# Loads of x, the natural adjacency and the node weights later and in parts, and products of zeros on TensorE from the start until the first y

## The edit

x is loaded in five parts (graph 0 for the output product, and the graphs of the four v and u products), of which the last three stand behind chunks 11, 21 and 36. The node weights move from behind chunk 6 to behind chunk 9, and adj_nat is loaded by groups of graphs behind chunks 16, 32, 48, 56 and 60 in place of whole behind chunk 12. The v and u products, the bias rows and the preparation of the output weights move to later tiles. TensorE multiplies zeros (bf16, 256 columns) 8 times before the first products and 7 times behind them, in place of 3 times with 512 columns before them.

```diff
--- before.py
+++ after.py
@@ -23,16 +23,18 @@
 DVE_FIRST, ACT_FIRST = (0, 1, 4, 5), (2, 3, 6, 7)
 LATE = 2
 RELU_LEAD = (3, 4, 5, 6, 7, 7)
-WARM_UP = 3
+WARM_FIRST, WARM_NEXT = 8, 7
 DMA = 16
 LN_EPS = 1e-5
 
 GROUPS = ((0, 1), (2, 3), (4, 5), (6,), (7,))
 PARTS = ((1, 3), (3, 5), (5, 7), (7, 8))
-PE_VU, PE_ROWS = (6, 11, 23, 29), 17
-ACT_VU, ACT_ROWS = ((0, 2), (0, 5), (1, 4), (1, 7)), (1, 1)
+PE_VU, PE_ROWS = (8, 29, 52, 84), 21
+ACT_VU, ACT_ROWS = ((0, 4), (1, 7), (3, 3), (5, 3)), (1, 3)
+PACK_CHUNK, X_CHUNK, NAT_CHUNK = 9, (11, 21, 36), (16, 32, 48, 56, 60)
+ADD_EYE = 15
 PE_NODE = (6, 10, 13)
-ACT_BIAS, ACT_PREP, ACT_NODE, ACT_ROOT = (0, 6), (1, 6), (3, 5), 6
+ACT_BIAS, ACT_PREP, ACT_NODE, ACT_ROOT = (0, 6), (2, 1), (3, 5), 6
 DVE_NORM = (29, 30, 30, 31, 31)
 
 
@@ -96,7 +98,7 @@
         quarter_eps = sb("quarter_eps", [N, 1])
         y_out = sb("y_out", [N, 2, 2, F])
         root_in = sb("root_in", [N, 1])
-        zeros = sb("zeros", [H, BANK], BF16)
+        zeros = sb("zeros", [H, 2 * N], BF16)
 
         z_ps = ps("z_ps", [H, Z_RING, TJ, N])
         act_bank = ps("act_bank", [H, BANK])
@@ -108,9 +110,10 @@
         edge_pack_in = sem("edge_pack_in")
         node_pack_in = sem("node_pack_in")
         out_pack_in = sem("out_pack_in")
-        x_in = sem("x_in")
-        adj_nat_in = sem("adj_nat_in")
+        x_in = [sem(f"x_in_{part}") for part in range(len(PARTS))]
+        adj_nat_in = [sem(f"adj_nat_in_{g}") for g in range(len(GROUPS))]
         neg_b_set = sem("neg_b_set")
+        x0_in = sem("x0_in")
         root_in_set = sem("root_in_set")
         zeros_set = sem("zeros_set")
         eps_set = sem("eps_set")
@@ -210,6 +213,14 @@
                 dst = adj_wide[:, t // CHUNK, t % CHUNK].rearrange("p j i -> p (j i)")
                 sp.dma_start(dst, adj_first[t]).then_inc(tile_in[t], DMA)
 
+            def x_part(part):
+                some = slice(*PARTS[part])
+                sp.dma_start(x_sb[:, some], x_ones[:, some]).then_inc(x_in[part], DMA)
+
+            def nat_part(g):
+                some = slice(GROUPS[g][0], GROUPS[g][-1] + 1)
+                sp.dma_start(adj_nat[:, some], adj_n[:, some]).then_inc(adj_nat_in[g], DMA)
+
             def adj_chunk(c):
                 if c >= A_RING:
                     sp.wait_ge(z_free, freed((c - A_RING) * CHUNK + CHUNK - 1, 1))
@@ -226,18 +237,20 @@
 
             sp.dma_start(first_pack[:], pack).then_inc(first_pack_in, DMA)
             sp.dma_start(edge_sb[:], edge_pack).then_inc(edge_pack_in, DMA)
-            for t in range(5):
+            for t in range(FIRST_TILES):
                 first_tile(t)
-            sp.dma_start(x_sb[:], x_ones).then_inc(x_in, DMA)
-            for t in range(5, FIRST_TILES):
-                first_tile(t)
+                if t == 5:
+                    sp.dma_start(x_sb[:, 0:1], x_ones[:, 0:1]).then_inc(x0_in, DMA)
+                    x_part(0)
             for c in range(FIRST_TILES // CHUNK, CHUNKS):
                 adj_chunk(c)
-                if c == 6:
+                if c in X_CHUNK:
+                    x_part(X_CHUNK.index(c) + 1)
+                if c in NAT_CHUNK:
+                    nat_part(NAT_CHUNK.index(c))
+                if c == PACK_CHUNK:
                     sp.dma_start(node_sb[:], node_pack).then_inc(node_pack_in, DMA)
                     sp.dma_start(out_sb[:], out_pack).then_inc(out_pack_in, DMA)
-                if c == 12:
-                    sp.dma_start(adj_nat[:], adj_n).then_inc(adj_nat_in, DMA)
                 if c == 40:
                     store(0)
                 if c == 56:
@@ -272,7 +285,7 @@
                 nc.gpsimd.tensor_tensor(y, each_v, each_u, ALU.add).then_inc(y_sum, 1)
                 if b and p == POOL_REST:
                     rest(b - 1)
-                if pair == PAIRS + 4:
+                if pair == ADD_EYE:
                     pool.wait_ge(out_pack_in, DMA)
                     nc.gpsimd.tensor_tensor(w_out_x, w_out_x, eye, ALU.add).then_inc(eye_added, 1)
             rest(B - 1)
@@ -403,8 +416,8 @@
 
         @block.vector
         def _(dve):
+            nc.vector.memset(zeros[:], 0.0).then_inc(zeros_set, 1)
             nc.vector.memset(root_in[:], 1.0).then_inc(root_in_set, 1)
-            nc.vector.memset(zeros[:], 0.0).then_inc(zeros_set, 1)
             nc.vector.memset(quarter_eps[:], 0.25 * LN_EPS).then_inc(eps_set, 1)
 
             dve.wait_ge(first_saved, 1)
@@ -499,19 +512,18 @@
 
             def vu_products(part):
                 lo, hi = PARTS[part]
-                if part == 0:
-                    pe.wait_ge(x_in, DMA)
-                else:
-                    pe.wait_ge(vu_saved, part)
-                if part == 2:
+                pe.wait_ge(x_in[part], DMA)
+                if part == 1:
                     pe.wait_ge(rows_saved, 1)
+                if part > 1:
+                    pe.wait_ge(norm_step, NORM * (part - 1))
                 for side, w in enumerate((w_v, w_u)):
                     ins = nc.tensor.matmul(node_bank[:, side * 2 * N:(side * 2 + hi - lo) * N], w,
                                            flat(x_sb[:, lo:hi]), start=True, stop=True)
                 ins.then_inc(vu_done, 1)
 
             def bias_rows():
-                pe.wait_ge(vu_saved, 2)
+                pe.wait_ge(vu_saved, 1)
                 pe.wait_ge(node_pack_in, DMA)
                 pe.wait_ge(b_wide_set, 1)
                 nc.tensor.matmul(node_bank[:, 0:H], b_wide[:], w_n1, start=True, stop=True).then_inc(rows_mm, 1)
@@ -547,10 +559,13 @@
                 first, size = GROUPS[g][0], len(GROUPS[g])
                 cols = size * N
                 if layer == 0:
+                    pe.wait_ge(adj_nat_in[g], DMA)
+                    if g == 0:
+                        pe.wait_ge(x0_in, DMA)
+                    if g < LAST:
+                        pe.wait_ge(vu_saved, min(g + 2, len(PARTS)))
                     if g == 0:
                         pe.wait_ge(node_pack_in, DMA)
-                        pe.wait_ge(vu_saved, len(PARTS))
-                        pe.wait_ge(adj_nat_in, DMA)
                     elif g < LAST:
                         pe.wait_ge(norm_step, NORM * g)
                     else:
@@ -578,11 +593,14 @@
                         mm = nc.tensor.matmul(dev_ps(g)[:, k * F:(k + 1) * F], node2[:, k * N:(k + 1) * N], w_out_h, start=False, stop=True)
                     mm.then_inc(node_mm, 1)
 
+            def keep_busy(times):
+                for _ in range(times):
+                    nc.tensor.matmul(rows(z_ps[:, 0, 0:2, :]), zeros[:, 0:H], zeros[:], start=True, stop=True)
+
             pe.wait_ge(zeros_set, 1)
-            for _ in range(WARM_UP):
-                nc.tensor.matmul(z_ps[:, 0, 0:HALF, :].rearrange("p j i -> p (j i)"), zeros[:, 0:H], zeros[:],
-                                 start=True, stop=True)
+            keep_busy(WARM_FIRST)
             first_products()
+            keep_busy(WARM_NEXT)
             pe.wait_ge(edge_pack_in, DMA)
             for b in range(B):
                 for t in range(TILES):
```

## The computation

```python
def gnn(x, adj, ...):                       # x (64, 128, 64), adj (64, 128, 128), float32
    innode  = broadcast x over rows:    (b, i, j, :) = x[b, j]
    outnode = broadcast x over columns: (b, i, j, :) = x[b, i]
    e_in = concatenate([innode, outnode], axis=-1)
    node2edge = relu(e_in @ W_e1 + b_e1)
    edge2edge = relu(node2edge @ W_e2 + b_e2)
    out = einsum('bij,bijh->bjh', adj, edge2edge)
    out = relu(out @ W_n1 + b_n1)
    out = relu(out @ W_n2 + b_n2)
    return concatenate([x, out], axis=-1) @ W_out + b_out

y = layernorm(x + gnn(x, adj, ...))         # over the last axis, eps 1e-5
```

## The kernel as it stood

| | |
|---|---|
| median of 3 executions | 250.6 us (249.18 to 298.75) |
| profiled execution | 251.1 us |
| its span on the slowest core | 249.3 us (cores 246.5 to 249.3) |
| granted clock of TensorE, by core | 0.990 to 0.996 |
| busy: PE, DVE, ACT, POOL | 239.8, 235.3, 235.6, 223.9 us |
| DMA | 68.78 MB, mean 276 GB/s |
| chain that ended last | PE 68%, DMA 14%, DVE 7%, ACT 7% |
| its long DMA piece | adj_wide<-adj_t, from 27.73 us for 32.50 us |
| edge products of TensorE (L534) | 510 recorded passes, two to a half tile |

### One profiled run, no edit

How to read it: one execution, slowest core, us unless ns; L and a number is a source line. 1 busy time by engine, 2 the same in 40 slices (tenths; PEclk the granted TensorE clock), 3 DMA queues, 4 the chain that set the end, 5 groups by cost and what they waited for, 6 DMA issues and landing times.

```text
span 249.3 us, 3846 instructions; the slowest of 8 cores (246.5 to 249.3 us)
## 1 busy us (share of the span) xinstructions
PE 239.8 (96%) x601; PEld 107.9 (43%) x601; DVE 235.3 (94%) x1318; ACT 235.6 (95%) x917; POOL 223.9 (90%) x77
## 2 busy tenths in 40 slices
PE   5999999998999999999999999999999999999972
PEld 2445444442434454444433445444433545444441
DVE  3997989988999999999999999999999999999993
ACT  5899998989899999999999999999999999999992
POOL 2999999999979999999999999999999999997000
PEclk9999999999999999999999999999999999999995
DMA  5999999999999999999999999999999999993000
GB/s 155 299 314 290 273 325 289 221 354 318 290 313 322 304 314 308 330 308 312 329 305 317 268 312 297 322 321 314 313 331 312 304 278 307 331 287 135 4 0 11
DMA packets 11587, 68.78 MB, mean 276 GB/s; under 512 B 2279, under 2 KB 2665, under 8 KB 3882
## 3 DMA queue, kind: packets, MB, share of 16 engines
q1 hardware_dynamic: 11562, 68.53, 90.2%
HBM read 68.26 MB, written 0.26 MB: 275 GB/s over the span
## 4 chain that ended last, share of the span: by engine, by line
PE 68%; DMA 14%; DVE 7%; ACT 7%; SPq 2%; issue 1%; POOL 0%; POOLq 0%
PE z_ps L534 63%; DMA adj_wide<-adj_t 13%; DVE prod L446 4%; ACT y_ring L311 3%; ACT prod L321 3%; DVE z_ps L446 2%; SPq L240 1%; DMA first_pack<-pack 1%; PE node_bank L544 1%; PE node_bank L578 1%; PE node_bank L509 1%; PE node_bank L569 1%; PE node_bank L561 1%; PE node_bank L565 1%; ACT node L351 1%
## 5 line engine op out<-in xcount | busy, mean ns | idle before, releaser
L534 PE MATMUL z_ps<-y_ring,edge_sb 128*128 128x512 f32 x510 | 225.6, 599 | 2.2 <-ACT y_ring L293 1.3
L272 POOL TENSOR_TENSOR y_ring<-vu 128x2048 f32<-128x2048 f32 x56 | 200.1, 3612 | 0.0
L446 DVE SCALAR_TENSOR_TENSOR prod<-z_ps,neg_b_e,adj_wide 128x256 f32<-128x256 f32 x392 | 167.8, 480 | 4.9 <-DMA adj_wide<-adj_t 4.5
L534 PEld LDWEIGHTS z_ps<-y_ring,edge_sb 128*128 128x128 f32 x510 | 93.4, 191 | 122.6 <-issue 66.2
L311 ACT ACTIVATE y_ring<-y_ring 128x2048 f32<-128x2048 f32 x62 | 119.9, 1935 | 0.8 <-POOL y_ring L272 0.6
L321 ACT ACTIVATE prod<-prod 128x128 f32<-128x128 f32 x392 | 108.2, 348 | 5.1 <-DVE z_ps L446 3.1
L321 ACT ACTIVATION_READ_ACCUMULATOR prod<-prod 128x1 f32 x392 | 78.0, 208 | 0.0
L446 DVE SCALAR_TENSOR_TENSOR z_ps<-z_ps,neg_b_e,adj_wide 128x128 f32<-128x128 f32 x240 | 75.0, 355 | 0.0
L446 DVE DVE_READ_ACCUMULATOR z_ps<-z_ps,neg_b_e,adj_wide 128x1 f32 x240 | 34.0, 142 | 0.0
L446 DVE DVE_READ_ACCUMULATOR prod<-z_ps,neg_b_e,adj_wide 128x1 f32 x392 | 32.8, 84 | 0.0
L272 POOL TENSOR_TENSOR y_ring<-first_vu 128x2048 f32<-128x2048 f32 x6 | 21.4, 3607 | 4.2 <-ACT first_vu L369 4.2
(11 more groups left out here) (65 smaller groups left out, 44.0 us busy)
## 6 DMA issues: line engine op xcount, KB each, us to landing
adj_wide<-adj_t SPq DMA_DIRECT2D x60, 1024.0 KB, 33.6
adj_wide<-adj_first SPq DMA_DIRECT2D x8, 512.0 KB, 11.0
adj_nat<-adj_n SPq DMA_DIRECT2D x1, 512.0 KB, 33.6
x_sb<-x_ones SPq DMA_DIRECT2D x1, 260.0 KB
out<-y_out SPq DMA_DIRECT2D x3, 64.0 KB, 32.7
node_sb<-node_pack SPq DMA_DIRECT2D x1, 161.0 KB, 23.1
first_pack<-pack SPq DMA_DIRECT2D x1, 97.5 KB
edge_sb<-edge_pack SPq DMA_DIRECT2D x1, 64.5 KB, 1.9
```

The source lines that it names most:

```text
L272: nc.gpsimd.tensor_tensor(y, each_v, each_u, ALU.add).then_inc(y_sum, 1)
L446: ins = nc.vector.scalar_tensor_tensor(out=prod[:, tile % P_RING, n:last + 1, :] if paired(tile, n) else e, in0=e, scalar=neg_b_e2[:], in1 ...
L534: nc.tensor.matmul(rows(z), w_e2, rows(y), start=True, stop=True).then_inc(z_ready, 1)
```

## Measured

Faster: a run takes 0.66% less time than it did.

The changed kernel took 247.97 us in the median of 6 executions (247.66 to 248.26), the kernel before 250.33 us (median of 6). The ratio is 0.9934 with a 95% interval of 0.9909 to 0.9958: 1.0 to 2.3 us less, and the median is 0.67 us above the 247.3 us of the prediction. The profiled execution took 248.26 us. The ratios here leave out executions in which cores ran at a lower granted clock, or which took over 1.5% more than the shortest of the same kernel (before the change one of six, 298.75 us).

What follows compares the result with a forecast made beforehand. VectorE was taken to set the pace, held up only by 4.5 us of waits for adjacency chunks from the full DMA queue; 3.3 us of these were counted as gone, 250.6 - 3.3 = 247.3 us, range 245.3 to 249.8.

Steps and rivals of the forecast that it cites:

- The step on VectorE as the pace-maker: From 8.94 us to the last tile VectorE waits only for adjacency chunks, 4.5 us in five waits, all before 60.2 us.
- The step on the zeros: In the first 9 us an earlier raised clock gives TensorE some 1.7 us, but alone moves nothing at the end.
- The second half of that step: The zeros keep TensorE, nearly as full as VectorE, from taking the place of the DMA as the limit.
- The term that was mis-sized: Of VectorE's 4.5 us of waits for adjacency chunks before 60.2 us, 3 to 3.5 us go.
- its terms, 2.0, 1 to 2 and 0.5 us: 0.61 MB less before chunk 16, a better rate in 40 to 50 us, and 163 KB of x less before chunk 4.
- a better rate: In 40 to 50 us the DMA queue, slowed by short rows of adj_nat, speeds up: 1 to 2 us more gain.
- The step that the later parts cost nothing: The same bytes come later in five parts, where the queue has gained a lead and VectorE waits for no load.

## Review

### Why the prediction was right in direction and range, and where it was too large

**What the measured gain is.** The main cause is that fewer bytes stand in the one DMA queue in front of the chunks of the adjacency that VectorE waits for in the first 60 us. VectorE, which otherwise works almost without a break, waited for those chunks 3.4 us in the mean of the eight cores before and 1.2 us after, and the median core became 1.95 us shorter (247.7 to 245.75 us). The size fits the bytes: 512 KB of adj_nat (the adjacency in natural layout) and 97 KB of x are 0.61 MB, at 305 to 311 GB/s 2.0 us. The price shows directly where the kernel before loads adj_nat two more times behind the first, 1.05 MB more: the typical core took 3.6 us more (3.4 by the bytes) and the kernel 2.1% more (ratio 1.0162 to 1.0256), mostly in one wait at 60 to 65 us, 2.9 to 5.5 us long on each of the eight cores.

**The step on VectorE as the pace-maker held, with two exceptions.** The prediction said that behind 8.94 us VectorE waits for nothing but adjacency, all before 60.2 us, so that the shorter waits go straight into the time. 2.2 us less of waits and 2.0 us less of span, in the means of the eight cores, bear that out. With half of the adjacency left unloaded (one tile read for two), the changed kernel fell to a ratio of 0.9819 of the original and the kernel before to 0.9838. The exceptions: one of the five waits of the slowest core stands at 64 us (0.4 us), and where the chunks came early, VectorE waited elsewhere. On core 6 of the kernel before it lost 0.8 us to the adjacency but 1.4 us between 10 and 90 us to TensorE's slow start and, most likely, its v and u products, which the change moves to later tiles.

**The step on the zeros held for the end.** The prediction said that they give TensorE 1.7 us and alone move nothing. The products of zeros alone, in the kernel before, gave a ratio of 1.0015 (0.9982 to 1.0049). TensorE's passes came 0.43 us apart in place of 0.86 us from 6 us on where the zeros worked; on the mean of the cores 1.5 passes stayed slow, of 4.0, so TensorE gained about 1.1 us and not 1.7. VectorE began at 8.8 to 9.2 us, no earlier than ever, because it makes the first y until then. The loads and the v and u products moved without the new zeros were faster than the kernel before: 0.9951 (0.9907 to 0.9994). The Trainium skill, TensorE: Matmul & The Clock Gate, Part 1, says that the array's clock runs at half rate, 1.2 GHz, until the engine has been busy, and at 2.4 GHz then. The pace of 0.86 and 0.43 us in these traces agrees, while the granted clock of the windows reads 1.00 in both stretches.

**The second half of that step is shown in part.** The prediction also said that the zeros keep TensorE from taking the place of the DMA as the limit. In the times nothing of that can be seen on top of the deferred loads: the typical core was 0.45 us longer with the zeros on one chip and 0.3 us shorter on another. In the waits it can. Between 10 and 90 us VectorE waits for TensorE 0.2 to 0.5 us on a few cores with the loads deferred and no new zeros, and not at all in the changed kernel, on none of 24 cores in three executions. In the kernel before with half of the adjacency, two cores with six slow passes lost 2 us to such waits and to those behind the v and u products, and two with three or four lost 0.8 us, with spans of 247 and 246 us. So the slow start may be worth about 1 us, but only on a core that does not wait for its loads; four cores of one execution say so, and no run changed the zeros alone with the loads out of the way.

**The term that was mis-sized: how much of the waits goes.** The prediction took 3 to 3.5 of the 4.5 us, although its terms, 2.0, 1 to 2 and 0.5 us, add up to 3.5 to 4.5 us; it counted 3.3 and gave only TensorE as the reason. Measured on the slowest core it is 1.8 us (4.7 to 2.9 us, the first tiles included), in the mean 2.2 us, and in the median of the times 2.4 us, by the ratio 1.0 to 2.3 us. That 247.3 us came within 0.7 us is in part luck, since the following two things were in the term and should not have been.

- It added 1 to 2 us for a better rate, since 40 to 50 us moved 249 GB/s and 50 to 60 us 338, and put that on short rows of adj_nat. The low stretch was on all eight cores (249 to 298 GB/s, then 308 to 345), but adj_nat landed at 54 to 58 us, in the fast stretch. Its rows are 4 KB (8 graphs of 512 bytes side by side in each partition), and the parts of the changed kernel have shorter ones, 1 KB and 512 bytes. With adj_nat loaded three times each further load cost about its bytes. What made 40 to 50 us slow is not known. The rate over 20 to 60 us, mean of the eight cores, did rise on the first chip, from 300 to 313 GB/s (0.54 MB, or 1.7 us), but on the second it was 306 GB/s with the zeros alone, 295 with the deferred loads alone and 306 with the whole change. So a better rate is not shown to come with the change, and how much of the 2.2 us it gave in the profiled execution stays open.
- It took the waits of the slowest core as if each core had them, and as if they were all of the same cause. They are the worst of eight draws: 0.8 to 4.7 us before, 0.2 to 2.9 us after. The queue is still full, and the slowest core after still waits at 24, 28, 72 and 79 us for late chunks. On a chip with more scatter the whole change was not even resolved (0.9975, 0.9944 to 1.0006), while its typical core was 1.25 us shorter. There the changed kernel with half of the adjacency brought its own slowest core from 251.1 to 246.2 us.

**The step that the later parts cost nothing.** The prediction said that they come where the queue has gained a lead and VectorE waits for no load. The queue itself took no longer for them: over the eight cores the queue was busy 88.3 to 90.6% of 16 engines' span before and 86.4 to 89.3% after, for the same 68.53 MB. The Trainium skill, DMA: Bandwidth & Descriptors, Bandwidth, gives the rule "Batch DMAs to ≥1 MiB for ≥75% of peak"; these traces show no loss from parts of 64 and 128 KB between chunks of 1 MB. The lead was not there, though. After the change VectorE waits for chunks at 70 to 89 us on four cores (0.4 to 1.2 us each, 0.3 us in the mean of the eight), where the trace before has no wait from 68 to 160 us. Whether the later parts cause these waits was not tested; with the zeros alone, on another chip, four cores waited there too (0.4 to 1.4 us, at 88 to 96 us). The later v and u product made GpSimd wait 2.5 us up to 28.5 us on the slowest core, which no wait of VectorE answers to.

**What stays open.** The share of adj_nat against x and the node weights: adj_nat alone gave 0.9974 (0.9940 to 1.0008), 0.95 us on the typical core, where the bytes say 1.7 us. In the traces of the two kernels 1.5 us of the waits that went stood behind 50 us, where adj_nat had been, and 0.8 us in front of it. The later v and u products were in every run with the later x, so their own worth was not measured. And why single cores receive late chunks in one execution and not in the next was not tried.

### What to carry to other kernels

When one engine is full from start to end and its only waits are for a full DMA queue, bytes in front of the last such wait cost about their transfer time, and moving them behind it gives about that (3.6 us for 1.05 MB added, 2.0 us of span for 0.61 MB moved). Count bytes over the sustained rate, over several windows and all cores. Do not add a better rate read from one dip before the trace shows that the suspected load was moving in it. Where the metric is the slowest of eight cores, read the waits of all of them, since the slowest core's own are the worst draw and only part of them is the steady cost. Raising TensorE's clock early gave nothing here while VectorE started later than TensorE's first results and lost the lead again to its loads. Before taking a cut of bytes as a relieved queue, look at the time to landing on every core.

### What the runs showed of the hardware

- The granted clock in the windows reads 1.00 in 6 to 8 us of the kernel before, while the same passes come 0.86 us apart there and 0.43 us apart after 8.84 us. The pace of equal instructions shows the half-speed start; that column did not.
- The end of the half-speed start differs by core in one execution: the last weight load at the slow pace starts at 8.0 to 10.7 us on the cores of the kernel before. With the same products of zeros two cores had none, the others one to four.
- In a full queue, halving the bytes did not halve the time on every core: with chunks of 512 KB four cores moved 153 or 154 GB/s at a DMA share of 0.93 to 1.01 and got a chunk after 34 to 35 us, the other four 144 to 146 GB/s at 0.47 to 0.49 after 4 us, in one execution.
- The span of a core of the kernel before varied from 245.9 to 253.1 us between executions on chip B, the first of the two other chips, and that of the changed kernel from 245.3 to 246.5 us on the chip of the prediction. With half of the adjacency bytes the cores of both kernels stayed within 245.4 to 248.3 us on chip B, in 7 executions. So the scatter shrank with the bytes, although in the profiled executions the queue stayed full on half of the cores.
